# A pre-norm attention and feed-forward block: the first half of x loaded in two transfers, its transposed high part made per channel half

## The diff under test

The first half of the first batch of x, four tiles in one transfer of 512 KB, becomes two transfers of two tiles, each with a semaphore; the first statistics wait for the first transfer and the third for the second. PE signals when the first channel half is staged, and ACT makes xt_hi of the first half in two copies of 512 columns. The projection weight is transposed into bank 2 of `acc` instead of bank 0, the bank that the first projection writes, and that projection waits for wq_hi and xt_hi before its first pass and for wq_lo before its second.

```diff
-                        sp.dma_start(x_tok[:, 0, 0:HT], x_dram[0, :, 0:HT]).then_inc(first_loaded, 16)
+                        sp.dma_start(x_tok[:, 0, 0:2], x_dram[0, :, 0:2]).then_inc(first_pair_loaded, 16)
+                        sp.dma_start(x_tok[:, 0, 2:HT], x_dram[0, :, 2:HT]).then_inc(first_loaded, 16)
...
             first_normalise(0, first_rstd)
-            weight_hi(0, wq_hi[:], acc[:, 0], 2.0)
-            staged_hi(xt_staged, 1, half(xt_hi, 0), xt_hi_ready)
+            weight_hi(0, wq_hi[:], acc[:, 2], 2.0)
+            staged_hi(first_channels, 1, xt_hi[:, 0, 0:HALF], first_hi, stage[:, 0])
+            staged_hi(xt_staged, 1, xt_hi[:, 1, 0:HALF], xt_hi_ready, stage[:, 1])
...
-                if t == 0 and isinstance(b, int) and b == 0:
-                    dve.wait_ge(first_loaded, 16)
+                if t in (0, 2) and isinstance(b, int) and b == 0:
+                    dve.wait_ge(first_pair_loaded if t == 0 else first_loaded, 16)
...
-            weight_lo(0, wq_lo[:], wq_hi[:], acc[:, 0], 2.0)
+            weight_lo(0, wq_lo[:], wq_hi[:], acc[:, 2], 2.0)
+            dve.wait_ge(first_hi, 1)
             staged_lo(xt_hi_ready, 1, half(xt_lo, 0), half(xt_hi, 0), xt_lo_ready)
...
-            def stage_half(src, h, staged, dst=stage):
+            def stage_half(src, h, staged, dst=stage, first=None):
                 for c in range(CH):
                     for t in range(HT):
                         ins = transpose(dst[:, c, t * P:(t + 1) * P], src[:, h * HT + t, c * P:(c + 1) * P])
+                    if c == 0 and first is not None:
+                        ins.then_inc(first, 1)
                 ins.then_inc(staged, 1)
...
-                        pe.wait_ge(wt_lo, 1)
+                        pe.wait_ge(wt_hi, 1)
+                        pe.wait_ge(first_hi, 1)
...
                 for n, (w, xt) in enumerate(passes):
+                    if b == 0 and g == 0 and n == 1:
+                        pe.wait_ge(wt_lo, 1)
...
-                stage_half(xn, h, xt_staged)
+                stage_half(xn, h, xt_staged, first=first_channels if b == 0 and h == 0 else None)
...
-            weight_t(acc[:, 0], raw_q)
+            weight_t(acc[:, 2], raw_q)
```

More of the change, by code:

```diff
@@ L160, in preln_block @@
         first_loaded = sem("first_loaded")
+        first_pair_loaded = sem("first_pair_loaded")
+        first_channels = sem("first_channels")
+        first_hi = sem("first_hi")
         first_chain = sem("first_chain")
```

## The program it belongs to

```python
def attn(x, W_qkv, temp, W_out, b_out):
    w = (x @ W_qkv.T).reshape(B, N, h, d).transpose(0, 2, 1, 3)
    norm = jnp.sqrt(jnp.sum(w * w, axis=-2, keepdims=True))
    w_normed = w / jnp.maximum(norm, 1e-12)
    logits = jnp.sum(w_normed * w_normed, axis=-1) * temp[None, :, :]
    Pi = jax.nn.softmax(logits, axis=1)
    Pi_n = Pi / (jnp.sum(Pi, axis=-1, keepdims=True) + 1e-08)
    dots = jnp.einsum('bhn,bhnd->bhd', Pi_n, w * w)[:, :, None, :]
    out = -(w * Pi[..., None]) * (1.0 / (1.0 + dots))
    return out.transpose(0, 2, 1, 3).reshape(B, N, D) @ W_out.T + b_out

def ffn(x, weight, disha):
    pooled = x.reshape(*x.shape[:-1], x.shape[-1] // 64, 64).sum(axis=-2)
    return jnp.einsum('bsd,od->bso', x, weight) + pooled @ disha

x = x + attn(layernorm(x), ...)
x = x + ffn(layernorm(x), ...)
```

## Where the time went without the edit

| | before |
|---|---|
| median of 3 runs | 406.95 us (406.8 to 407.54) |
| the profiled execution's own time | 406.72 us |
| span of the profiled execution | 405.0 us |
| PE busy | 391.2 us, 97% |
| DVE busy | 337.5 us, 83% |
| ACT busy | 288.4 us, 71% |
| POOL busy | 304.2 us, 75% |
| granted TensorE clock, mean | 0.999 |

### Profiler output for the unedited kernel

How to read it: one execution, slowest core, us unless ns; L and a number is a source line. 1 busy time by engine, 2 the same in 40 slices (tenths; PEclk the granted TensorE clock), 3 DMA queues, 4 the chain that set the end, 5 groups by cost and what they waited for, 6 DMA issues and landing times.

```text
span 405.0 us, 8334 instructions
## 1 busy us (share of the span) xinstructions
PE 391.2 (97%) x3024; PEld 356.3 (88%) x3024; DVE 337.5 (83%) x835; ACT 288.4 (71%) x635; POOL 304.2 (75%) x310
## 2 busy tenths in 40 slices
PE   8898989999999999999999999999999999999886
PEld 7667979999898989989898998989899998988885
DVE  5988878987988898888888898798889886887975
ACT  3685688696968779695977869597777969485330
POOL 2476368889697888879697888969788897954542
PEclk9999999999999999999999999999999999999999
DMA  7420030503204050401305050320505020202022
GB/s 272 156 86 2 1 105 2 208 2 121 88 27 183 2 209 1 169 40 78 132 1 210 2 208 2 107 102 2 208 2 209 0 105 3 104 2 105 0 103 106
DMA packets 6536, 35.07 MB, mean 87 GB/s; under 512 B 928, under 2 KB 1888, under 8 KB 2656
## 3 DMA queue, kind: packets, MB, share of 16 engines
q1 hardware_dynamic: 6144, 34.21, 22.5%
q10 hardware_dynamic: 352, 0.33, 0.3%
HBM read 17.76 MB, written 16.78 MB: 85 GB/s over the span
## 4 chain that ended last, share of the span: by engine, by line
PE 86%; DVE 7%; ACT 2%; POOL 1%; issue 1%; DMA 1%; DVEq 0%; ACTq 0%; SPq 0%
PE acc L1094 44%; PE acc L1083 19%; PE stage L1045 13%; PE logit L1134 4%; PE spread L1160 3%; PE logit L1045 2%; DVE ln_stats L703 1%; DMA x_tok<-in_L_attn_x_dram 1%; DVE u_ch L785 1%; DVE xt_lo L635 1%; POOL u_lo L329 1%; ACT z_scaled L487 1%; ACT u_hi L476 0%; POOL ln_rstd L360 0%; PE spread L1045 0%
## 5 line engine op out<-in xcount | busy, mean ns | idle before, releaser
L342 POOL TENSOR_TENSOR x<-x,z_scaled 128x512 f32<-128x512 f32 x60 | 77.3, 1302 | 15.6 <-ACT z_scaled L487 15.6
L329 POOL TENSOR_TENSOR u_lo<-u_ch,u_hi 128x1024 fp32r<-128x1024 f32 x29 | 69.9, 2410 | 14.6 <-ACT u_hi L468 14.5
L334 POOL TENSOR_TENSOR x_tok<-x_tok,bias 128x2048 f32<-128x2048 f32 x16 | 73.9, 4619 | 2.5 <-DVE raw_f L662 2.5
L450 ACT ACTIVATE x1t_hi<-stage 128x1024 fp32r<-128x1024 f32 x31 | 31.9, 1028 | 34.2 <-PE stage L1045 34.2
L825 DVE TENSOR_TENSOR x<-x_tok,acc 128x512 f32<-128x512 f32 x64 | 42.3, 678 | 16.2 <-PE acc L1094 16.0
L1094 PE MATMUL acc<-wf_hi,x1t_hi 128*128 128x256 f32 x256 | 54.4, 294 | 0.2
L1094 PE MATMUL acc<-wo_hi,u_hi 128*128 128x256 f32 x256 | 54.1, 293 | 0.3 <-ACT z_scaled L487 0.3
L360 POOL TENSOR_TENSOR ln_rstd<-ln_var,neg_half 128x8 f32<-128x8 f32 (+1 forms) x32 | 51.5, 1610 | 2.5
L1094 PE MATMUL acc<-wf_hi,x1t_lo 128*128 128x256 f32 x256 | 51.6, 283 | 0.0
L1094 PE MATMUL acc<-wo_hi,u_lo 128*128 128x256 f32 x256 | 51.5, 283 | 0.0
L1094 PE MATMUL acc<-wo_lo,u_hi 128*128 128x256 f32 x256 | 51.5, 282 | 0.0
(11 more groups left out here) (116 smaller groups left out, 906.6 us busy)
## 6 DMA issues: line engine op xcount, KB each, us to landing
x_tok<-in_L_attn_x_dram SPq DMA_DIRECT2D x15, 1024.0 KB, 5.5
out_dram<-x SPq DMA_DIRECT2D x15, 1024.0 KB, 4.2
x_tok<-in_L_attn_x_dram SPq DMA_DIRECT2D x2, 512.0 KB, 5.7
out_dram<-x SPq DMA_DIRECT2D x4, 256.0 KB, 2.6
raw_q<-in_L_attn_W_qkv_dram ACTq DMA_DIRECT2D x1, 256.0 KB, 5.3
raw_f<-in_L_ffn_weight_dram SPq DMA_DIRECT2D x1, 256.0 KB, 5.2
raw_o<-in_L_attn_W_out_dram SPq DMA_DIRECT2D x1, 256.0 KB, 5.5
bias<-in_L_attn_b_out_dram SPq DMA_DIRECT2D x1, 128.0 KB
```

What stands on the lines that cost most here:

```text
L329: nc.gpsimd.tensor_tensor(u_lo[:, c], u_ch[:, c], u_hi[:, c].bitcast(F32), ALU.subtract).then_inc(u_lo_ready, 1)
L334: nc.gpsimd.tensor_tensor(x_tok[:, slot], x_tok[:, slot], bias[:].unsqueeze(1).to_broadcast([P, TILES, D]), ALU.add).then_inc(biased, 1)
L342: nc.gpsimd.tensor_tensor(x1[:, q, pair], x1[:, q, pair], z_scaled[:, pair], ALU.add).then_inc(out_ready, 1)
```

## Measured

Run time stayed within half a per cent, up by 0.14%.

The kernel after the change takes 407.61 us (median of 22 runs, 407.24 to 407.89) against 406.95 us before (22 runs). The ratio is 1.0014, with a 95% interval of 1.0009 to 1.0020: slower by 0.14%, where 406.45 us was forecast, and outside the range. The profiled execution of the kernel after has a span of 405.9 us, 0.9 us more than the one before.

A forecast was written before the change was run, and what follows sets the result against it. The prediction took the start to be bound by work mostly on DVE, with PE limiting the early load's gain to 0.2 us unless the copy was halved. 406.95 us less 0.5 gave 406.45, range 405.7 to 407.2.

The forecast's parts named there:

- What bounds the start: First 23 us: a thread of work mostly on DVE sets the end, so a gain there reaches it nearly whole.
- When the second transfer lands: Load of x's first half: the rest lands where the whole did (5.91 us), or up to 0.3 us later.
- The first pair: Statistics on DVE: two of four, 0.7 of 1.42 us, run before the rest lands; variance and rstd 0.4 to 0.7 earlier.
- The halved copy of xt_hi: Staging copy: two of 0.60 us replace one of 1.02, ending near 12.05, not 12.59; xt_lo starts about 0.5 us earlier.
- The rival that was named: Second transfer about 1 us late, statistics 0.3 us later, 407.3 us; chance 0.11 for slower by over 0.2%.

## Looking back

### Why the prediction failed

The forecast was 0.5 us of gain, and 0.66 us was lost. **The main cause is the split of the first load**: its second transfer landed at 7.43 us where the single transfer had landed at 5.91. With only the split undone the kernel took 406.95 us against 406.81 before, a ratio of 1.0002 with an interval of 0.9993 to 1.0011, and the load landed at 5.83 us again.

**What bounds the start: right in the main.** The prediction said that the start hangs on one thread of work from the load through DVE, and that a shift there reaches the end nearly whole. (It had DVE running almost without a gap in it; in fact DVE stands idle for 1.13 us while POOL makes rstd, in both kernels, which passes a shift on all the same.) The shift had the other sign: the statistics ended 0.87 us later, the subtraction xt_lo started 0.78 us later, the logit matmuls at 23 us came 0.79 us later, and the median rose by 0.66 us.

**When the second transfer lands: wrong, and this is the step that failed.** The prediction put it "where the whole did, or up to 0.3 us later for the added issue and the smaller packets". It came 1.52 us later. Those 0.3 us were to cover both causes and were read from no row. The second transfer was issued 0.45 us after the first, and with ACT's loads out of the way the split as a whole cost 0.56 us; the rest of the 1.5 us arose beside other loads. From 2 to 4 us of the profile the loads of x moved 84 pieces before and 81 after, while ACT's loads moved 141 and 148; the pieces of x had shrunk from 4 KB to 2 KB, so x moved 0.34 MB before and 0.16 MB after. With ACT's loads held back the same stretch shows equal bytes, 0.44 MB in 112 pieces and 0.45 MB in 234. That looks as if a piece beside another queue's traffic were worth a turn whatever its size, but this is not shown, and it can't be all: ACT's queue got none of the bytes that x lost (0.14 and 0.15 MB), and from 4 to 5 us x moved 107 pieces after the change and 55 before, with the same 0.19 MB, beside 110 and 82 pieces of ACT's. The Trainium skill (DMA: Bandwidth & Descriptors, "Queues, rings and completion order") says that each DMA engine goes round robin between the queues that have work, switching when it has drained a packet, which is a group of several such pieces. The unchanged counts of 2 to 4 us agree with turns that don't go by bytes; the ratio of the two queues was about 1 to 1.7 or 1.8 there, not 1 to 1, and from 4 to 5 us it was 1 to 1.5 before the change and about 1 to 1 after. No run here shows how many pieces make a turn.

How the 1.5 us divides is known in part. The split cost 0.56 us with ACT's loads out of the way, 1.00 us beside them with the later loads of x held, and 1.5 to 1.6 us beside both. Halving the number of ACT's pieces at the same bytes brought the second transfer from 7.43 to 6.67 us. In time, the larger part arises before 4 us, by when 160 KB of the first half had started and not 336. A smaller part lies in stragglers: 247 of the 256 pieces had started by 6 us, when 31 pieces of the later loads had started too, but the last one started at 6.91 us; with the later loads held it started at 5.70. Why the later loads of x, issued behind on the same queue, add to the price of the split is not settled: they delay a single transfer by 0.65 to 0.73 us (5.18 to 5.83 or 5.91) and the split by 1.25 us (6.18 to 7.43). Nor was the size of the pieces ever changed in one transfer with all else equal: a single transfer of 2 KB pieces landed at 5.89 and 5.70 us, but in the first of these runs ACT's load had gone ahead of it, and in the second it came only after 4 us. So that the smaller pieces do the harm, and not the second transfer itself, is argued and not shown. The counts of 2 to 4 us and the run with fewer pieces of ACT's speak for it; the two runs with a single transfer of small pieces do not.

**The first pair: half right.** It did land early, at 5.4 us, and two statistics ran ahead of the rest. But the third has to wait for the later landing, and DVE stood idle for 1.32 us in between. The gain of 0.7 us of statistics was real, and the landing took more than twice as much: 1.52 us later less the 0.65 us that the shorter tail of statistics saves is the 0.87 us found.

**The halved copy of xt_hi: not tested by the outcome.** The prediction said that with the load early PE would be the limit, and that the halved copy would then give 0.5 us. The load never came early. With one transfer and all else of the change, xt_lo started at 12.57 us against 12.63: the halved copy, the other bank and the later wait for wq_lo move nothing, as DVE is itself busy until then. There the copy's two halves ended at 12.46 us and wq_lo on DVE at 12.54.

**The rival that was named.** The prediction's strongest way to end slower was that very transfer landing about 1 us late, at 407.3 us. It named the right event with too small a size. The chance of 0.11 stood for slower by over 0.2%, which did not happen: the measured 0.14% lies in the class within 0.2% that had 0.60. What failed there is the range, whose upper end of 407.2 us left out even this rival's own 407.3. The profile before gave reason for a wider one: in it ACT's queue moved 141 pieces beside 84 of x from 2 to 4 us.

### What to carry to other kernels

Splitting the load at the head of a critical chain helps only if its last part lands later by less than what the work on the first part saves. Here that was 0.65 us of statistics: a last landing 1.52 us later lost 0.66 us of time, and one 0.76 us later left the logit matmuls within 0.02 us of where they were. So the number to estimate is that last landing and not the first. When tiles lie side by side in a partition's row, cutting by tiles also halves the contiguous piece, and here such a load got half the bytes at first while another queue was active: count in the DMA view which other loads move in the same microseconds, by pieces as well as by MB. If an early part is wanted, first look at what else moves then: here, with the single transfer kept, holding ACT's loads brought its landing from 5.83 to 4.85 us and holding the later loads of x to 5.18, though each then delays what it holds. With ACT's loads held the kernel took 411.98 us; with the later loads of x held one execution took 406.52 us, within the spread of the kernel before (406.43 to 407.59).

### What the runs showed of the hardware

- Two queues beside each other kept their count of pieces when one of them had its pieces halved: 84 and 141 from 2 to 4 us before, 81 and 148 after. They did not from 4 to 5 us (55 and 82 before, 107 and 110 after), nor from 2 to 4 us with the later loads of x held (97 and 153, then 120 and 183). Alone, the same queue moved 0.44 and 0.45 MB in 2 us with large and with small pieces.
- The first issue of a load of x on SP's queue took 0.38 us for 128 partitions with one run of tiles, but 0.57 us for 64 partitions and 0.65 us when the source had a gap; the issue right behind it, of the unchanged second half, also took 0.58 us in the latter kernel instead of 0.43, so the shape alone is not shown to be the reason. In both kernels ACT's load, issued at nearly the same time, was through some 2 us sooner: the sum over the weight began at 3.84 and 3.59 us, and at 6.03 us with one plain transfer.
- Cutting by partitions kept pieces of 4 KB and gave a slower kernel than cutting by tiles, 408.02 us, though its later half landed sooner (6.8 and 7.43 us): all four statistics had to wait for it. The Trainium skill (DMA: Bandwidth & Descriptors, "Rules for kernel authors") advises one transfer over 128 partitions in place of two over halves, as both halves use the same engines; the trace agrees, with the later half landing at 6.8 us against 5.83 for the whole, though each of its issues took longer as well.
